# A fixed order of attention's items on TensorE, and the score maxima added to q there

**Profile.** One profiled execution on the slowest core, in us unless ns is written; L12 is line 12 of the kernel. 1 busy time (PEld: TensorE's weight loads), 2 busy tenths in 40 slices (PEclk: granted clock), 3 DMA queues, 4 the chain that ended last, 5 costly groups with the idle time before them and its releaser, 6 DMA issues.

```text
span 228.9 us, 4957 instructions; the slowest of 8 cores (226.4 to 228.9 us)
## 1 busy us (share of the span) xinstructions
PE 212.2 (93%) x1867; PEld 168.2 (73%) x1867; DVE 160.9 (70%) x330; ACT 152.7 (67%) x314; POOL 37.8 (17%) x54
## 2 busy tenths in 40 slices
PE   8869699899999999999889979999989999999994
PEld 8759478454554544545347979999989999999994
DVE  1657497888888787877113478698698888878652
ACT  3375233867889877677882278887686888888540
POOL 9259820000000404040400100600000000000000
PEclk9999799999999999999999999999999999999999
DMA  6962564679800000500060005536634465300001
GB/s 173 215 174 76 226 266 182 251 184 250 276 31 0 3 0 3 183 4 1 3 183 3 0 0 188 177 127 205 229 114 154 156 205 168 129 4 0 0 3 46
DMA packets 16136, 26.27 MB, mean 115 GB/s; under 512 B 1416, under 2 KB 13200, under 8 KB 16112
## 3 DMA queue, kind: packets, MB, share of 16 engines
q1 hardware_dynamic: 16112, 25.96, 35.4%
HBM read 19.98 MB, written 0.26 MB: 88 GB/s over the span
## 4 chain that ended last, share of the span: by engine, by line
PE 72%; ACT 9%; DVE 6%; DMA 5%; issue 4%; SPq 2%; POOLq 2%; ACTq 0%; DVEq 0%
PE psum L1135 18%; PE psum L1117 17%; PE psum L1054 9%; PE psum L981 7%; PE psum L925 6%; PE psum L1041 6%; ACT prob L563 5%; DMA ctx_raw<-in_ctxT 4%; DVE mx L678 3%; PE psum L918 2%; PE psum L1007 2%; POOLq L349 2%; ACT w_hi L539 1%; PE psum L996 1%; ACT o_sb L545 1%
## 5 line engine op out<-in xcount | busy, mean ns | idle before, releaser
L678 DVE TENSOR_REDUCE mx<-psum 128x2 f32<-128x800 f32 (+2 forms) x64 | 61.2, 989 | 15.7 <-PE psum L981 15.2
L563 ACT ACTIVATE prob<-psum 128x512 f32<-128x512 f32 (+1 forms) x112 | 57.3, 564 | 16.9 <-PE psum L1041 16.6
L751 DVE TENSOR_TENSOR w_lo<-w_raw,w_hi 128x512 fp32r<-128x512 f32 x56 | 38.4, 686 | 13.1 <-ACT w_hi L539 13.0
L539 ACT ACTIVATE w_hi<-w_raw 128x512 fp32r<-128x512 f32 x64 | 40.2, 629 | 0.0
L1135 PE MATMUL psum<-w_hi,h_hi 128*128 128x256 f32 x128 | 36.3, 283 | 1.2 <-issue 1.1
L1054 PE MATMUL psum<-prob,v_sb 128*17 128x256 f32 (+1 forms) x416 | 34.6, 385 | 1.8 <-ACT o_sb L545 1.8
L1135 PE MATMUL psum<-w_hi,h_lo 128*128 128x256 f32 x128 | 35.9, 281 | 0.0
L1135 PE MATMUL psum<-w_lo,h_hi 128*128 128x256 f32 x128 | 35.9, 280 | 0.0
L598 ACT ACTIVATE r_sb<-psum,cols_c 128x256 f32<-128x256 f32 x64 | 30.3, 473 | 4.7 <-PE psum L1117 3.5
L1117 PE MATMUL psum<-xT_hi,w_hi 128*128 128x256 f32 x128 | 33.2, 282 | 0.0
L1117 PE MATMUL psum<-xT_hi,w_lo 128*128 128x256 f32 x128 | 32.9, 280 | 0.0
(11 more groups left out here) (143 smaller groups left out, 277.7 us busy)
## 6 DMA issues: line engine op xcount, KB each, us to landing
w_raw<-in_W SPq DMA_DIRECT2D x16, 1024.0 KB, 6.7
k_st<-kp_hi SPq DMA_DIRECT2D x14, 200.2 KB, 2.2
k_st<-kp_lo SPq DMA_DIRECT2D x7, 200.2 KB, 2.3
ctx_raw<-in_ctxT SPq DMA_DIRECT2D x2, 400.0 KB, 9.3
q_st<-qp_hi SPq DMA_DIRECT2D x4, 128.0 KB, 2.1
ctx_raw<-in_ctxT SPq DMA_DIRECT2D x1, 402.0 KB, 3.5
ctx_raw<-in_ctxT SPq DMA_DIRECT2D x1, 399.0 KB, 10.1
wk_raw<-in_wk SPq DMA_DIRECT2D x1, 256.0 KB, 4.4
```

What stands on the lines that cost most here:

```text
L539: eng.activation(dst, raw, ACT.Copy).then_inc(S_("we_hi"), 1)
L563: eng.activation(prob[gs % PR][0:r, 0:len(tiles), h, :], score_bank(gs, h)[0:r, 0:S * len(tiles)] .rearrange("p (n s) -> p n s", s=S), ACT ...
L678: eng.tensor_reduce(mx2[:, g % 2, st, :, c], slot_of(item).rearrange("p (h t) -> p h t", h=HG)[:, :, 0:real_width(c)], AX.X, ALU.max).then ...
L751: eng.tensor_tensor(dst, raw, hi.bitcast(fp32), ALU.subtract).then_inc(S_("we_lo"), 1)
```

**Timings so far.**

- time, three runs: 229.87, 230.36, 230.88 us; median 230.36
- profiled execution: 230.7 us, span of its slowest core 228.9 us (cores 226.4 to 228.9)
- busy share of the span: TensorE 93%, VectorE 70%, ScalarE 67%, GpSimd 17%
- chain that ended last: PE 72%, ACT 9%, DVE 6%, DMA 5%, issue 4%
- 70 to 80 us (attention): TensorE 9.56 us busy, VectorE 8.09, ScalarE 8.99
- granted TensorE clock, mean: 0.993 of full speed on that core

**Computes.**

```python
q, k, v = layernorm(x) @ wq + bq, ctx @ wk + bk, ctx @ wv + bv   # 16 heads of 16, context of 1601 rows
attn = softmax(q @ k.T / sqrt(16)) @ v                           # (4, 16, 512, 1601) scores
x = x + tanh(g_xattn) * (attn @ wo + bo)
n = layernorm(x)
gates = entmax15(n @ Wr + br)                                    # 8 experts, all of them computed
h = relu(n @ W1[e] + b1[e])
x = x + tanh(g_ffn) * sum_e gates[:, e] * (h @ W2[e] + b2[e])
```

**Modification.** Each step's items now go to two places, before and after that step's PV, by a table; PV runs one step behind the scores instead of two. The turn moves from the fifth step to the sixth; in the seventh group, which has fewer items, it goes from the sixth step to the fifth. The turn begins with a product of q's stacked rows with the identity, issued before the wait for the maxima; the turned maxima accumulate on it, and ScalarE copies the sum into q's rows. VectorE no longer reads the turn's slot, so the count of slots read leaves turns out. A unit waits for q and k only where the first of its kind does.

```diff
+        ITEM_PLAN = ((1, 1), (0, 1), (0, 0), (1, 0), (1, 1), (1, 0), (1, 1))
         def group_items(g):
-            steps = [[] for _ in range(STEPS)]
-            more = with_turn(g + 1, units(g + 1, LEAD, UNITS)) if g + 1 < NG else []
-            for i, item in enumerate(more):
-
-                last = g + 2 == NG
-                steps[(STEPS - 2 if item[0] == "turn" else i) if last else i * STEPS // len(more)].append(item)
+            queue = with_turn(g + 1, units(g + 1, LEAD, UNITS)) if g + 1 < NG else []
+            steps = []
+            for first, second in ITEM_PLAN:
+                steps.append((queue[:first], queue[first:first + second]))
+                queue = queue[first + second:]
+            assert not queue
             if g:
-                steps[NORM_AT + (g == NG - 1)].append(("output", g - 1))
+                steps[NORM_AT][0].insert(0, ("output", g - 1))
                 if g % GK == 0:
-                    steps[TURNED_AT].append(("attn", g // GK - 1))
+                    steps[TURNED_AT][1].append(("attn", g // GK - 1))
             return steps
...
-        LAG_V = 2
+        LAG_V = 1
+        PV_AFTER = [[gs - LAG_V] if gs >= LAG_V else [] for gs in range(NG * STEPS)]
...
+                def maxima_in(g):
+
+                    eng.wait_ge(S_("slot_made"), pos_of["turn", g] + 1)
+                    eng.activation(q_st[:, g, :], slot_of(("turn", g))[:, 0:S], ACT.Copy).then_inc(S_("q_added"), 1)
...
-                        if gs >= PR:
-                            eng.wait_ge(S_("pv_step"), gs - PR + 1)
                         eng.wait_ge(S_("scores_made"), gs + 1)
...
-                        for item in ITEMS[g][step]:
+                        for item in ITEMS[g][step][0] + ITEMS[g][step][1]:
                             if item[0] == "attn":
                                 attn_hi(item[1])
+                            if item[0] == "turn":
+                                maxima_in(item[1])
                         if g and step == LAG_V - 1:
                             copy_output(g - 1)
...
-                def maxima_in(g):
-
-                    item = ("turn", g)
-                    eng.wait_ge(S_("slot_made"), pos_of[item] + 1)
-                    eng.tensor_tensor(q_st[:, g, :], slot_of(item)[:, 0:S], q_st[:, g, :].bitcast(fp32), ALU.add)\
-                       .then_inc(S_("slot_read"), 1)
...
                 def max_unit(g, st, c, u):
                     item = ("unit", g, st, c, u)
-                    wait_q(eng, g // GP)
-                    wait_k(eng, g, c)
+                    if u == 0:
+                        wait_q(eng, g // GP)
+                    if u % (UNITS // 2) == 0:
+                        wait_k(eng, g, c)
...
                     eng.wait_ge(S_("ident_made"), 2)
+                    wait_slot(item)
+                    eng.matmul(slot_of(item)[:, 0:S], ident_r[:, :], q_st[:, g, :], start=True, stop=False,
+                               skip_group_check=True)
 
                     if g == 0:
                         eng.wait_ge(S_("m_step"), SPLIT_STEPS)
                     else:
                         eng.wait_ge(S_("late_m_step"), g * SPLIT_STEPS)
-                    wait_slot(item)
                     for i in range(ST):
                         last = eng.matmul(slot_of(item)[:, 128 * i:128 * i + 128],
                                           mpad[:, i, :, :].rearrange("p h r -> p (h r)"), ident_r[:, :],
-                                          start=True, stop=True)
+                                          start=False, stop=True, skip_group_check=True)
...
                     if step == 0:
 
-                        eng.wait_ge(S_("slot_read"), pos_of["turn", g] + 1)
+                        eng.wait_ge(S_("q_added"), g + 1)
                     scores(gs)
-                    if gs >= LAG_V:
-                        weigh_v(gs - LAG_V)
-                    for item in ITEMS[g][step]:
+                    for item in ITEMS[g][step][0]:
                         MAKE[item[0]](*item[1:])
+                    for done in PV_AFTER[gs]:
+                        weigh_v(done)
+                    for item in ITEMS[g][step][1]:
+                        MAKE[item[0]](*item[1:])
```

More of the change, by code:

```diff
@@ L243, in group_items @@
         def group_items(g):
-            steps = [[] for _ in range(STEPS)]
-            more = with_turn(g + 1, units(g + 1, LEAD, UNITS)) if g + 1 < NG else []
-            for i, item in enumerate(more):
-                last = g + 2 == NG
-                steps[(STEPS - 2 if item[0] == "turn" else i) if last else i * STEPS // len(more)].append(item)
+            queue = with_turn(g + 1, units(g + 1, LEAD, UNITS)) if g + 1 < NG else []
[4 more added lines that the diff above has]
+            assert not queue
             if g:
-                steps[NORM_AT + (g == NG - 1)].append(("output", g - 1))
+                steps[NORM_AT][0].insert(0, ("output", g - 1))
                 if g % GK == 0:
-                    steps[TURNED_AT].append(("attn", g // GK - 1))
+                    steps[TURNED_AT][1].append(("attn", g // GK - 1))
             return steps
         ITEMS = [group_items(g) for g in range(NG)]
-        THROUGH = PRO + [item for steps in ITEMS for items in steps for item in items] \
+        THROUGH = PRO + [item for steps in ITEMS for first, second in steps for item in first + second] \
             + [("output", NG - 1), ("attn", KT - 1)]
@@ L267, in score_bank, with reads, turn_there @@
             return bank[4 + (HG * gs + h) % 3]
+        def reads(p):
+            return sum(item[0] != "turn" for item in THROUGH[:max(p, 0)])
         def slot_needs(item):
             p = pos_of[item]
-            return p if p >= LAST_OUTPUT else p - 1
+            return reads(p if p >= LAST_OUTPUT else p - 1)
+        def turn_there(item):
+            p = pos_of[item]
+            return THROUGH[p - 2][1] if 2 <= p < LAST_OUTPUT and THROUGH[p - 2][0] == "turn" else None
         def ctx_lo(eng, c):
@@ L524, in _ @@
                 evacuate(("q",))
-                for job in JOBS[job_at["k", 0, 1]:]:
+                def maxima_in(g):
+                    eng.wait_ge(S_("slot_made"), pos_of["turn", g] + 1)
+                    eng.activation(q_st[:, g, :], slot_of(("turn", g))[:, 0:S], ACT.Copy).then_inc(S_("q_added"), 1)
+                later = [what for _, what in PRO_STEPS if what in job_at or what == ("turn", 0)]
+                for job in JOBS[job_at["k", 0, 1]:len(HEAD)] + later:
+                    if job == ("turn", 0):
+                        maxima_in(0)
+                        continue
                     evacuate(job)
@@ L681, in maximum @@
                     if u == UNITS - 1:
-                        eng.wait_ge(S_("slot_read"), pos_of[item] + 1)
+                        eng.wait_ge(S_("slot_read"), reads(pos_of[item] + 1))
                         if g > 1:
@@ L693, in maximum @@
                                 eng.wait_ge(S_("m_step"), i + 1)
-                def maxima_in(g):
-                    item = ("turn", g)
-                    eng.wait_ge(S_("slot_made"), pos_of[item] + 1)
-                    eng.tensor_tensor(q_st[:, g, :], slot_of(item)[:, 0:S], q_st[:, g, :].bitcast(fp32), ALU.add)\
-                       .then_inc(S_("slot_read"), 1)
-                    if g == 0:
-                        prepare_routes()
                 def divide(g):
@@ L721, in attn_lo @@
                        .then_inc(S_("slot_read"), 1)
-                READ = dict(unit=maximum, turn=maxima_in, low=low_part, output=divide, attn=attn_lo)
+                READ = dict(unit=maximum, low=low_part, output=divide, attn=attn_lo)
                 for kind, *more in PRO_READS + THROUGH[len(PRO):]:
@@ L730, in _ @@
                            .then_inc(S_("residual_made"), 1)
-                    READ[kind](*more)
+                    if kind != "turn":
+                        READ[kind](*more)
+                    elif more == [0]:
+                        prepare_routes()
                 eng.wait_ge(S_("o_projected"), 1)
@@ L972, in wait_slot @@
                         eng.wait_ge(S_("slot_read"), slot_needs(item))
+                    if turn_there(item) is not None:
+                        eng.wait_ge(S_("q_added"), turn_there(item) + 1)
                 def max_unit(g, st, c, u):
                     item = ("unit", g, st, c, u)
-                    wait_q(eng, g // GP)
-                    wait_k(eng, g, c)
+                    if u == 0:
+                        wait_q(eng, g // GP)
+                    if u % (UNITS // 2) == 0:
+                        wait_k(eng, g, c)
                     wait_slot(item)
@@ L1012, in turn_attn @@
                     item = ("attn", k)
-                    eng.wait_ge(S_("slot_read"), pos_of["output", GK * k + GK - 1] + 1)
+                    eng.wait_ge(S_("slot_read"), reads(pos_of["output", GK * k + GK - 1] + 1))
                     wait_slot(item)
```

(16 more changed lines are left out.)

**After the run.** The edit saved 1.3% of the run time.

The changed kernel takes 227.5 us (227.04 to 227.67, four runs) against 230.35 us before, 2.85 us or 1.3% less; the ratio is 0.987, interval 0.9845 to 0.9896. Its profiled execution has a span of 225.7 us on the slowest core, cores 223.8 to 225.7.

The account below looks back on a forecast made before the run. The prediction took TensorE to bound attention, though narrowly. Its terms summed as 230.36 - 2.1 + 1.0 + 0.4 + 0.5 - 0.4 - 1.2 = 228.6 us, with a range of 226.6 to 231.0 us.

Parts of the forecast that it names:

- TensorE's two waits a group: Attention, six full groups: TensorE's idling before PV and before the turn, 0.45 us a group, mostly goes; 2.1 us saved.
- The identity products: TensorE, at each turn: the added product costs about 0.12 us, so 1.0 us over eight turns.
- ScalarE's copies: Third and fourth groups, where weight conversions nearly fill ScalarE: the copies lengthen the group, 0.4 us in all.
- VectorE's relief: The 0.41 us add leaves VectorE, off the path in attention; its lighter prologue may give 0.4 us back.
- Fewer switches of shape: TensorE: output and turn beside PV spare switches of matmul shape, about 1.2 us saved, an allowance rather than a reading.
- The seventh group loses 0.5 us by its earlier turn: Seventh group: the turn stands closer behind its last unit, with 0.5 us allowed for that wait.
- The way to slower: TensorE waits on exponentials where ScalarE carries conversions or the copy, 0.3 us a group; 231.8 us; slower given 0.17.

**Why the prediction was right in direction and short in size.**

The prediction was 228.6 us, 1.8 us faster; it was 227.5 us, 2.85 us faster, inside the range. The main cause is the new order on TensorE, the table of places and the short lag together: put alone into the kernel before, it shortened the stretch from the first to the last weight load of the scores ("the stretch") from 78.9 to 76.4 us, 2.5 of the 2.9 us. The rest is a cost and a gain that nearly cancel: the identity product with ScalarE's copy adds 0.6 us (76.4 to 77.0), and the waits that the change drops on the way give 1.0 us (77.0 to 76.0). The sum fell short by 1.1 us because it left out the 1.0 us of the dropped waits and reckoned 1.4 us for products and copies that cost 0.6; a gain of 0.4 us that did not come hid part of that. Its largest guess, 1.2 us for fewer switches of matmul shape, had no reading behind it: that something of that size came is luck, as far as the runs show.

- *TensorE's two waits a group go away, 2.1 us.* Right. The changed kernel's TensorE has no idle time left before PV in 50 to 106 us, where it had 1.6 us, and waits before the turn only in the seventh group. Of the two reasons given for the turn's wait, its later place was enough: with the order alone, without the product, that wait was gone from the full groups; with the product in the old order TensorE still waited, 1.1 us, ahead of the product. But the short lag works only with the table. With the lag of one step alone the stretch was 79.2 us, 0.3 longer than before, since PV then waited for the exponential, and the time 230.53 us. With product, copy and dropped waits in place, the table with a lag of two shortened it from 78.8 to 77.8 us, where TensorE still waited 1.8 us for the output's copy, and the lag of one then took it to 76.0. With the items of each step all behind PV it was 81.6 us, since two units back to back wait for VectorE's reductions of 0.99 us each.
- *The identity products cost 1.0 us, ScalarE's copies 0.4 us more where conversions fill it.* The sign was right, the size too large: together 0.6 us in the stretch. The turn in the chain grew from 0.41 to 0.36 + 0.17 = 0.53 us, the 0.12 us that was reckoned, but the count of eight paid turns was too high: the first lies in the projections, ahead of this stretch, and that of the seventh group stands where TensorE waits anyway (10.19 us between output copies with product and copy, 10.22 with the add, both with the waits). The third and fourth groups do take longer, 9.82 us against 9.65 in the second, but equally so with the add still on VectorE (9.83 against 9.66), so in the new order the copy isn't what lengthens them. In the old order, with product and copy, they grew from 10.39 to 10.65 us, 0.5 in all, about what was allowed for the copies; that it was the copies there wasn't tested.
- *The waits that units and exponentials no longer make.* This was the step that failed: the sum gave them no term. Putting them back cost 1.0 us of the stretch, the second largest part of the change. The profile shows them as event-semaphore instructions, 52 on ScalarE's sequencer of 0.017 us each and 48 more of 0.051 us each ahead of TensorE's weight loads, every one as long as the next, so none held its engine until something came. The program has 4,980 instructions with them against 4,880 without. The last group, which has ScalarE's alone, lost 0.24 us by them; which kind cost the rest wasn't tested. The Trainium skill, "Perfetto Trace Analysis", section "Identifying Dependency Chains", says that an instruction that waits on several engines may get separate event-semaphore instructions ahead of it; the trace agrees for the units, which wait for transfers and for VectorE, and shows the same for the exponentials' 52, whose two waits are both on TensorE.
- *VectorE's relief.* That the 0.41 us add was off the path was right: in the new order, product and copy in the add's place made the stretch 0.6 us longer (76.4 to 77.0), and in the old order the time with them was 230.5 us, ratio 0.9998. The 0.4 us that it was to give in the projections did not come: on core 0 the scores began at 38.3 us before and at 38.7 us after.
- *Fewer switches of shape, first without a figure, then with an allowance of 1.2 us.* Something of that size is there, but what causes it is not shown. With the order alone, the same matmuls and the same waits, TensorE was busy 73.2 us of the stretch against 74.5 before, 1.3 us less, beside 1.3 us less idle time. The third group fell from 10.38 to 9.83 us there, 0.43 us of it idle time (before, 0.26 a group ahead of PV and 0.17 ahead of the turn) and 0.12 busy time; in the second group it was 0.33 busy time. Ends of matmuls are modelled, and no run changed the switches alone: the run with all items behind PV measured the units' spacing instead.
- *The seventh group loses 0.5 us by its earlier turn.* Near: its output copies lay 9.62 us apart before and 10.03 us after, and TensorE waits 0.5 us for GpSimd's split of the maxima. With the order alone they lay 10.22 us apart, so the order does it and not the product. A later turn for that group alone wasn't run.
- *The way to slower, TensorE waiting on each exponential.* The mechanism is real, and was seen with the lag alone. The items ahead of PV are what keep it away: in the changed kernel PV's matmuls wait 0.3 us for exponentials in all of attention.

What stays open is a part of the times. The order alone differs from the changed kernel by 0.4 us in the stretch but by 0.5% in the ratio (0.9923 and 0.987), and the dropped waits by 1.0 us and 0.9%. Cores that kept the full clock follow the stretch: their median span was 227.1 us before and 224.6 with the order alone in one set of runs, 226.6 before and 224.95 with the waits back in another, and 224.1 in the changed kernel. The time is that of the slowest core, and in those two kernels it had lost two or three us more in some runs: in the one trace of theirs that caught it, by a fall of the granted clock in the last group. Four runs of the changed kernel show no core above 225.9 us, but that is too few to say that its order prevents the fall.

**What to carry to other kernels.**

When one engine is busy 95% of a stage, look for the order in which its pieces stand, not only for work to move: a consumer one step behind its producer needs other work between them, and two jobs for a slower reader should not stand back to back. Change lag and placement together, since here the lag alone lost 0.3 us, the table alone gave 1.1 and both gave 2.5 to 2.8, and price waits that are already met: they are instructions.

**What had not been expected.**

Waits that were already met cost a stage bound by TensorE 1.0 us of 77; without them the whole program has 100 instructions fewer, 52 on ScalarE and 48 ahead of TensorE's weight loads. The chain hardly shows them: as pieces of 0.01 to 0.02 us marked "issue" or by a sequencer's name.

TensorE's clock fell to 0.50 of full speed, 1.2 GHz of 2.4, on core 7 in the last group of attention with the order alone: from 104 to 110 us TensorE had been busy 1.19, 1.65 and 1.79 us of each 2 us, and core 3 with the same busy times kept the full clock. PV then took 0.98 to 1.05 us in the chain instead of 0.56 to 0.63, and the core's last output copy started at 120.4 us instead of about 118.1. With all items behind PV it fell on core 2 at about 112 us, after 3.64 and 3.35 us busy in the two spans of 4 us before. The Trainium skill, "TensorE: Matmul & The Clock Gate", Part 1, says that the gate has two rates only, half and full; the windows of core 7 at 0.50 and 1.00 agree, and those between them (0.57 and 0.73) can be read as holding a change.
